# Eight consecutive tokens to a partition, in-partition prefix sums on GpSimd, and h made transposed

## The diff under test

Partition `p` now holds the eight consecutive tokens `8p` to `8p + 7` of each sequence, where it held tokens `p`, `128 + p` and so on. The prefix sums within a partition are seven additions on GpSimd a sequence, made in place in `wkv`; one product of the last sums with a strict triangle gives each partition the offset of all partitions below, for the whole sequence. GpSimd also adds the offsets and multiplies the denominator by `1 + exp(-q)`, which VectorE did out of PSUM. The products for u and g take the weights as the stationary side and 512 tokens at once, so h comes out transposed. A mix now has five stages with slots of their own, starting in two of every three slots from slot 1 to slot 23; 10 blocks go ahead instead of 8. `tail` shares memory with `x_t`, `half` and `quarter` with `vw`, `picked` with `pair`.

```diff
-    x_dram = x.rearrange("(t p) d -> p t d", p=P)
+    x_dram = x.rearrange("(s p t) d -> p s t d", p=P, t=TPS)   # TPS = 8
...
-        AHEAD = NB // 2
+        AHEAD = 10
...
-        mix_slot = [min(2 * m + 1, m + AHEAD + 1) for m in range(NB)]
+        mix_slots = []
+        for m in range(NB):
+            begin = m + m // 2 + 1
+            divide = begin + 5 if m % 2 and m < NB - 1 else begin + 4
+            mix_slots += [[begin, begin + 1, begin + 2, divide, divide + 1]]
...
-            for ch in range(2):
-                o = empty("sums", m, ch)
-                for t in range(TPB):
-                    tile_no = TPB * odd + t
-                    dst = o[:, t * P:(t + 1) * P]
-                    mm = pe.matmul(dst, tri[:], wkv[:, odd, ch, t, :], start=True, stop=tile_no == 0)
-                    if tile_no:
-                        before = wkv[:, odd, ch, 0, :] if tile_no == 1 else prior[:, PRIOR[tile_no - 2], ch, :]
-                        mm = pe.matmul(dst, ones[:], before, start=False, stop=True)
-                mm.then_inc(sum_mm, 1)
+        def sequence_offset(seq):
+            pe.wait_ge(prefix_d, 7 * seq + 7)
+            o = empty("off", seq)
+            pe.matmul(o[:, 0:2 * P].rearrange("p (c d) -> p c d", c=2), tri[:], wkv[:, (2 * seq + 1) % 4, :, TPB - 1, :],
+                      start=True, stop=True).then_inc(off_mm, 1)
...
             for kind, w in (("g", 1), ("u", 0)):
-                o = empty(kind, m)
-                for t in range(TPB):
-                    tok = slice(t * P, (t + 1) * P)
-                    mm = pe.matmul(o[:, tok], flipped[:, tok], w_sw[:, w * P:(w + 1) * P], start=True, stop=True)
-                mm.then_inc(uv_mm, 1)
-
-        def turn_h(m):
-            pe.wait_ge(h_d, m + 1)
-            flip(empty("ht", m), s_gate).then_inc(ht_mm, 1)
+                pe.matmul(empty(kind, m), w_sw[:, w * P:(w + 1) * P], flipped[:], start=True,
+                          stop=True).then_inc(uv_mm, 1)
...
-        def take_sum(m):      # ScalarE; take_h is gone too
-            act.copy(sum_kv[:], bank("sums", m, 1)).then_inc(sum_out, 1)
+        def take_offset(seq):
+            act.wait_ge(off_mm, seq + 1)
+            wait(act, share_d, 6 * seq)
+            o = bank("off", seq)
+            act.activation(offset[:, 0, :], o[:, 0:P], ACT.Copy, bias=CUM_EPS).then_inc(off_out, 1)
+            act.copy(offset[:, 1, :], o[:, P:2 * P]).then_inc(off_out, 1)
...
+        def prefixes(m):      # GpSimd, in place of the sums of tiles
+            buf = m % 4
+            pool.wait_ge(kv_d, m + 1)
+            done = prefix_steps(m - 1) if m else 0
+            for t in range(0 if m % 2 else 1, TPB):
+                below = wkv[:, buf, :, t - 1, :] if t else wkv[:, buf - 1, :, TPB - 1, :]
+                wait(pool, prefix_d, done)
+                pool.tensor_tensor(wkv[:, buf, :, t, :], wkv[:, buf, :, t, :], below, ALU.add).then_inc(prefix_d, 1)
+                done += 1
+        def divisors(m):      # GpSimd
+            buf = m % 4
+            shape = [P, TPB, P]
+            pool.wait_ge(off_out, 2 * (m // 2) + 2)
+            pool.tensor_tensor(wkv[:, buf, 0], wkv[:, buf, 0], offset[:, 0, None, :].broadcast_to(shape),
+                               ALU.add).then_inc(share_d, 1)
+            pool.wait_ge(share_d, 3 * m + 1)
+            pool.wait_ge(eq_d, 5 * m + 5)
+            pool.tensor_tensor(wkv[:, buf, 0], wkv[:, buf, 0], q_exp[:, buf], ALU.mult).then_inc(share_d, 1)
+            pool.tensor_tensor(wkv[:, buf, 1], wkv[:, buf, 1], offset[:, 1, None, :].broadcast_to(shape),
+                               ALU.add).then_inc(share_d, 1)
...
             for m in mixed(n, 2):
                 weigh_values(m)
+                prefixes(m)
+            for m in mixed(n, 3):
+                if m % 2 == 0:
+                    divisors(m)
             if cur:
                 pool.wait_ge(hot_d, 4 * n + 3)
             if second and n > -2:
                 deviation(n + 2)
                 normalise(n + 2)
+            for m in mixed(n, 3):
+                if m % 2:
+                    divisors(m)
...
-        def divisor(m):       # VectorE
-            dve.scalar_tensor_tensor(y[:], by_tile(bank("sums", m, 0)), CUM_EPS, q_exp[:, m % 2], ALU.add,
-                                     ALU.mult).then_inc(y_d, 1)
```

More of the change, by code:

```diff
@@ L237, in emit, with dram_rows, totalled @@
         order += [(1, m) for m in range(NB - AHEAD, NB)]
-        mix_slot = [min(2 * m + 1, m + AHEAD + 1) for m in range(NB)]
+        mix_slots = []
[3 more added lines that the diff above has]
+            mix_slots += [[begin, begin + 1, begin + 2, divide, divide + 1]]
         def rows_of(m):
             return slice(m * TPB, (m + 1) * TPB)
+        def dram_rows(dram, m):
+            return dram[:, m // 2, (m % 2) * TPB:(m % 2 + 1) * TPB, :]
         def mixed(n, stage):
-            return [m for m in range(NB) if mix_slot[m] + stage == n]
+            return [m for m in range(NB) if mix_slots[m][stage] == n]
         def mixed_by(n, stage):
-            return len([m for m in range(NB) if mix_slot[m] + stage <= n])
+            return len([m for m in range(NB) if mix_slots[m][stage] <= n])
+        def totalled(n):
+            return [m // 2 for m in mixed(n, 2) if m % 2]
         def schedule(body):
@@ L271, in stream_uses @@
                 cur, nxt, second = n >= 0, 0 <= n + 1 < SLOTS, n + 2 < SLOTS
-                uses += [("yt", m, 0) for m in mixed(n, 3)]
+                uses += [("yt", m, 0) for m in mixed(n, 4)]
                 if nxt:
@@ L276, in stream_uses @@
                     uses += [("down 1", n, j) for j in range(4)]
-                uses += [(kind, m, 0) for m in mixed(n, 3) for kind in ("g", "u")]
+                uses += [(kind, m, 0) for m in mixed(n, 4) for kind in ("g", "u")]
                 if nxt:
@@ L286, in stream_uses @@
                     uses += [("turn", n + 2, 0)]
-                uses += [("o", m, 0) for m in mixed(n, 3)]
-                uses += [("sums", m, j) for m in mixed(n, 2) for j in range(2)]
+                uses += [("o", m, 0) for m in mixed(n, 4)]
+                uses += [("off", seq, 0) for seq in totalled(n)]
                 uses += [("zt", m, 0) for m in mixed(n, 0)]
@@ L317, in taken_out @@
                 return qkv_out, 3 * m + j + 1
-            if kind == "sums":
-                return (sum_out, m + 1) if j else (y_d, 3 * m + 1)
-            return {"yt": yt_out, "g": silu_d, "u": h_d, "ht": ht_out, "o": mix_d, "zt": zt_out}[kind], m + 1
+            if kind == "off":
+                return off_out, 2 * m + 2
+            return {"yt": yt_out, "g": silu_d, "u": h_d, "o": mix_d, "zt": zt_out}[kind], m + 1
         twice = [P, TPB * GR, 2]
-        PRIOR = [0, 1, 2, 0, 1, 3]
         N_IDENT = 4
@@ L383, in body @@
                 if cur and order[n][0]:
-                    rows = rows_of(order[n][1])
+                    m = order[n][1]
                     sp.wait_ge(res_d, n + 1)
-                    sp.dma_start(out_dram[:, rows, :], x_all[:, rows, :]).then_inc(out_d, 16)
+                    sp.dma_start(dram_rows(out_dram, m), x_all[:, rows_of(m), :]).then_inc(out_d, 16)
             schedule(body)
@@ L471, in mix_out @@
                     tok = slice(t * P, (t + 1) * P)
-                    mm = pe.matmul(o[:, tok], flipped[:, tok], w_o[:], start=True, stop=True)
+                    mm = pe.matmul(o[:, tok], s_gate[:, tok], w_o[:], start=True, stop=True)
                 mm.then_inc(o_mm, 1)
@@ L535, in body @@
             def body(n, cur, nxt, second, odd):
-                for m in mixed(n, 3):
+                for m in mixed(n, 4):
                     turn_y(m)
@@ L565, in body @@
                     gates(n, 3)
-                for m in mixed(n, 3):
+                for m in mixed(n, 4):
                     mix_out(m)
-                for m in mixed(n, 2):
-                    running_sums(m)
+                for seq in totalled(n):
+                    sequence_offset(seq)
                 if cur:
@@ L636, in take_turned @@
                 act.copy(xs[:, odd, 0, :], bank("turn", m)).then_inc(xcp_d, 1)
-                wait(act, xlo_d, m)
+                wait(act, res_d, m - 2)
                 act.copy(x_t[:], bank("turn", m)).then_inc(xcp_d, 1)
@@ L642, in take_residual @@
                 act.wait_ge(up_mm, 4 * n + 4)
-                wait(act, res_d, n)
-                act.activation(flat(tail), flat(acc[:]), ACT.Copy, scale=0.5).then_inc(acc_out, 1)
+                act.wait_ge(xlo_d, min(n + 3, SLOTS))
+                act.activation(tail[:], flat(acc[:]), ACT.Copy, scale=0.5).then_inc(acc_out, 1)
             def rows_there(n):
@@ L753, in take_gate @@
                 act.wait_ge(uv_mm, 2 * m + 1)
[L754 to L760, removed]
+                wait(act, o_mm, m)
+                act.activation(s_gate[:], bank("g", m), ACT.Silu).then_inc(silu_d, 1)
             def body(n, cur, nxt, second, odd):
```

(44 more changed lines are left out.)

92 lines of the change are left out of this document (38 added, 54 removed).

## The computation

```python
x = x + 0.5 * ffn(layernorm(x))      # x: (8 sequences, 1024 tokens, 128), float32
x = x + attn(layernorm(x))
x = x + 0.5 * ffn(layernorm(x))

def attn(x):                         # all weights 128 wide
    q, k, v = split(rms_norm(x) @ w_qkv.T)
    w = exp(rms_norm(k));  kv = w * v
    w = cumsum(w, axis=1);  kv = cumsum(kv, axis=1)     # over the 1024 tokens
    y = sigmoid(rms_norm(q)) * kv / (w + 1e-6)
    u, g = split(y @ w_swiglu.T)
    return x + (u * silu(g)) @ w_out.T

def ffn(x):      # product-key experts: top 8 of 128 + 128 keys per head, 4 heads, 2048 experts
    ...          # similarities, two top-k and a third over sums, softmax
    return silu(x @ w_gate.T) * (x @ w_up.T) @ w_down.T + experts
```

## Baseline

| | before |
|---|---|
| median of 3 runs | 1629.46 us (1629.36 to 1629.51) |
| the profiled execution | 1627.54 us |
| its span | 1625.8 us |
| TensorE matmul (PE) busy | 1551.1 us, 95% |
| VectorE (DVE) busy | 1557.3 us, 96% |
| ScalarE (ACT) busy | 1056.3 us, 65% |
| GpSimd (POOL) busy | 424.2 us, 26% |
| chain that ended last, by engine | PE 55%, DVE 30%, issue 6%, ACT 3%, DMA 3% |
| DVE busy before 1600 us | 1552.62 us |
| four transposes of h a block (L407, 64 in all) | 9.7 us |
| GpSimd's sums of tiles (`prior`, L909) | 40 of 1210 ns and 8 of 728 ns |
| reciprocal on DVE (L1136) | 16 of 3345 ns |

### One profiled run, no edit

The page is one execution under the profiler, slowest core; times in us unless marked ns, Lnnn a source line. Parts: engine busy times, 40 slices in busy tenths (PEclk is TensorE's granted clock), DMA queues, the critical chain, the costliest instruction groups (busy, mean ns, idle before and its releaser), DMA issues.

```text
span 1625.8 us, 54606 instructions
## 1 busy us (share of the span) xinstructions
PE 1551.1 (95%) x21680; PEld 1400.6 (86%) x21680; DVE 1557.3 (96%) x6012; ACT 1056.3 (65%) x2852; POOL 424.2 (26%) x335
## 2 busy tenths in 40 slices
PE   2999999999999999999999999999999999999997
PEld 1788899888988988889888989889988998888987
DVE  5999999999999999999999999999999999999994
ACT  4467676666756666666675877778777855555631
POOL 4111222322123231232312234322432233111101
PEclk8999999999999999999999999999999999999999
DMA  6111101111101111001111011110111011111011
GB/s 181 28 28 28 28 2 28 28 28 28 28 3 35 28 35 28 22 15 28 35 28 34 8 22 35 28 34 2 28 35 28 8 28 34 34 35 34 14 26 37
DMA packets 34095, 48.60 MB, mean 30 GB/s; under 512 B 4528, under 2 KB 14896, under 8 KB 33712
## 3 DMA queue, kind: packets, MB, share of 16 engines
q1 hardware_dynamic: 33840, 45.11, 12.0%
HBM read 7.34 MB, written 4.19 MB: 7 GB/s over the span
## 4 chain that ended last, share of the span: by engine, by line
PE 55%; DVE 30%; issue 6%; ACT 3%; DMA 3%; SPq 2%; POOL 1%; POOLq 0%; DVEq 0%; ACTq 0%
PE acc L528 16%; PE gate L517 9%; DVE sg L1125 5%; PE stream L493 4%; PE stream L494 4%; PE stream L495 4%; DVE idx_y L980 3%; DVE hot_b L1115 3%; PE stream L431 3%; DMA vbd<-vw 2%; DVE cand_x L962 2%; DVE top_y L967 2%; DVE pos L1006 2%; DVE idx_x L976 2%; PE acc L532 2%
## 5 line engine op out<-in xcount | busy, mean ns | idle before, releaser
L528 PE MATMUL acc<-upw,sg 128*128 128x128 f32 x4096 | 485.8, 277 | 0.0
L528 PEld LDWEIGHTS acc<-upw,sg 128*128 128x128 f32 x4096 | 470.6, 193 | 2.2
L612 ACT ACTIVATE sg<-stream 128x512 f32<-128x512 f32 x512 | 305.6, 597 | 213.3 <-PE stream L495 186.4
L493 PE MATMUL stream<-xs,down 128*128 128x128 f16 x2048 | 351.2, 220 | 7.6 <-DVE x_all L1152 6.0
L494 PE MATMUL stream<-xs,down 128*128 128x128 f16 x2048 | 351.0, 219 | 0.0
L495 PE MATMUL stream<-xs,down 128*128 128x128 f16 x2048 | 351.0, 219 | 0.0
L1125 DVE TENSOR_TENSOR sg<-sg,gate 128x1024 f32<-128x1024 f32 x256 | 305.2, 1208 | 30.9 <-PE gate L517 30.9
L517 PEld LDWEIGHTS gate<-vbd,hot_b 128*128 128x128 f16 x8192 | 258.3, 99 | 45.1 <-DMA vbd<-vw 38.2
L517 PE MATMUL gate<-vbd,hot_b 128*128 128x64 f16 x8192 | 266.3, 194 | 30.5 <-DMA vbd<-vw 21.7
L1115 DVE TENSOR_TENSOR hot_b<-iota_b,b 128x4096 f16<-128x4096 f16 x128 | 292.4, 2304 | 0.0
L915 POOL TENSOR_TENSOR x_all<-x_all,tail 128x512 f32<-128x512 f32 x32 | 40.6, 1270 | 788.1 <-DVE hot_b L1115 759.6
(11 more groups left out here) (146 smaller groups left out, 2798.6 us busy)
## 6 DMA issues: line engine op xcount, KB each, us to landing
vbd<-vw SPq DMA_DIRECT2D x128, 192.0 KB, 3.8
vbd<-vw SPq DMA_DIRECT2D x128, 64.0 KB, 2.0
out<-x_all SPq DMA_DIRECT2D x16, 256.0 KB, 2.9
sg<-down_t SPq DMA_DIRECT2D x1, 1024.0 KB, 7.7
x_all<-x SPq DMA_DIRECT2D x1, 512.0 KB, 4.1
sg<-w_gu_t SPq DMA_DIRECT2D x1, 256.0 KB, 5.4
w_qkv<-w_qkv_t SPq DMA_DIRECT2D x1, 192.0 KB, 3.7
sg<-w_queries SPq DMA_DIRECT2D x1, 128.0 KB, 4.0
```

What stands on the lines that cost most here:

```text
L493: pe.matmul(o, down[:, 0, e], xs[:, odd, 0, tok], start=True, stop=False)
L528: pe.matmul(acc[:, t, :], sg[:, t % 2, a, :], upw[:, a, :], start=(a == 0), stop=False)
L612: act.activation(sg[:, t % 2, 4 * j:4 * j + 4, :].rearrange("p a t -> p (a t)"), bank(f"down {t}", m, j), ACT.Silu).then_inc(dn_out, 1)
```

## A guess before measuring

TensorE was taken to bound the slots with attention and VectorE the others. From 1629.5 us, 10.9 for VectorE's divisor operation and 20 of its idle time came off, start and tail unchanged: 1598 us, range 1586 to 1613.

## On the chip

About level: a run takes 0.29% more time than it did.

The kernel after takes 1632.09 us (median of 9 runs, 1630.13 to 1635.11); beside it the kernel before takes 1627.08 us (median of 9, 1624.77 to 1629.51). The ratio is 1.0029, 95% interval 1.0017 to 1.0040. The forecast was 1598 us, with 1586 to 1613 as the range.

What follows compares the result with a forecast made beforehand.

Steps and rivals of the forecast that it cites:

- TensorE sets the pace of the slots with attention: Slots with attention, 1100 to 1150 us: TensorE busy all 50 us, VectorE 48.5, so TensorE was taken as the bound there.
- 20 of VectorE's 29 us of idle time in mid-run come back: Between the first 50 us and 1600 us: less TensorE work a block, about 4 us, returns 20 us of VectorE's idle time.
- VectorE loses 10.9 us: On VectorE: the operation that made the divisor goes away, taking 10.9 us off the kernel's time.
- GpSimd's 71 us more are off the path unless they delay the normalised rows: On GpSimd: 48 operations, 61 us, and prefix steps for tile sums, 10 us, cost nothing unless rows for transposes come late.
- its slower case: In 28 attention slots GpSimd delays similarities and maxima by 1 us each, and its reads slow VectorE: 1638 us; slower 0.04.
- TensorE's net of minus 67 us: On TensorE: sums' products 57 us, transposes 9.7 and u and g perhaps 4 saved; offsets cost about 4; 4.2 a block.

## Review

### Why the prediction was wrong

The forecast was 1598 us: 10.9 us from a VectorE operation that goes away, and 20 us of VectorE's waits given back by TensorE, which loses some 67 us of work. Measured was 1632 us, 0.3% above the kernel before. The sum began from 1629.5 us, the median of three runs; nine gave 1627.1, so 2.4 us of the forecast's miss were hidden by that.

**Main cause.** VectorE set the pace in the kernel before, and the change did not shorten VectorE's own time: it took a 10.9 us operation off it and made others 11.1 us longer, by setting GpSimd to work beside them. With GpSimd's three new operations a block cut to one column, and every wait kept, VectorE's busy time fell from 1559.2 to 1548.6 us and the kernel from 1.0029 to 0.9948 of the kernel before, 13 us. With all of the work done, but in an order that keeps GpSimd's last operation off VectorE's pair sums (and with useless matmuls that fill TensorE's idle time), it took 1619.1 us, 0.9949, where the filling alone gave 0.9994. The other large term, 20 us of VectorE's waits given back, did not come at all: between 50 and 1600 us VectorE was idle for 29.3 us before and 30.0 after. TensorE's saving turned into idle time of its own, and with its lower clock that cost 5.7 us, by the run with the idle time filled.

**Step by step:**

- *TensorE sets the pace of the slots with attention.* Wrong, and the step that failed worst. It was read from a 50 us window in which TensorE was busy all of it and VectorE 48.5. But such a window counts the time in which instructions are in work and not what would follow if there were fewer. In the slots from 1040 to 1310 us VectorE waited once a slot, 1.4 to 2.0 us, at a slot's first gate product, and in the others once a block, mostly 0.8 to 1.1 us. Leaving nearly all of the running sums' products out of the kernel before, 416 matmul instructions, made it 0.45% slower (1.0031 to 1.0058), not 1% faster. TensorE then waited 19.6 us for VectorE's divisor and some 17 us for its residual, since the program fills a PSUM bank only after it was read.
- *20 of VectorE's 29 us of idle time in mid-run come back.* None came. VectorE's wait for the gates was 30.9 us before and 33.3 after, in both kernels one wait a block and two at the tail. It lies at a slot's start, and less work on TensorE elsewhere in the slot did not shorten it: in the kernel before, with the sums' products left out, it rose to 37.1 us. When the idle times were filled it fell to 23.0 us, and VectorE's idle time in all to 60.6 us from 68.5 before. So some 8 us is what the change could have had of the 20 with the clock kept up, and the lower clock took it away.
- *VectorE loses 10.9 us.* The size was right, but the sum counted it alone. The pair sums went from 13.3 to 21.1 us and the one-hots from 292.4 to 295.7.
- *GpSimd's 71 us more are off the path unless they delay the normalised rows.* The sum was near (66 us), partly by luck: the three new operations a block took 80.6 us for 61, some of them held up by one-hots, the prefix steps took 3.9 us more than the sums of tiles for 10, and an operation that the change doesn't touch (`rqk`) took 16.7 us less. The "unless" named the wrong way. The normalised rows were not late: TensorE's wait for them is one of 12.6 us at the start in both kernels. GpSimd's operations held up VectorE's that take both inputs from SBUF. The forecast had this as the second half of its slower case, without a price from a row; the trace of before had one, since nine one-hots were 0.17 to 0.39 us longer where they began while GpSimd added tiles, and a tenth 1.49 us longer beside a GpSimd product of 2.35 us.
- *TensorE's net of minus 67 us.* Its busy time fell by 43. The sums' 480 matmul instructions had been busy for 56.9 us (57 computed), and the eight offset products cost 5.4 us (4 expected), but u and g as 512-column products took 31.8 us against 32.1, so nothing of the 4 us. That makes some 61 us; the rest of the difference was not traced to its parts. Work stretched by the lower clock is in it.
- *The clock* was not in the forecast. The kernel before ran at 2.4 GHz without a break from 114 to 1550 us. After, one stretch of 3.4 us at 1.2 GHz lies at 250.5 us and six more between 440 and 1241 us, three of them 1.1 to 1.3 us after a TensorE idle time of 2.2 us, and three 0.4 to 0.7 us after two of 1.4 and 0.7 us. A group of three slots with two such stretches took 153.1 us and one without 150.6. After a stretch VectorE's wait for the gates was 2.4 to 2.5 us, without one 0.8. With 152 useless matmul instructions in the idle times, one stretch was left of seven between 200 and 1500 us and the kernel became 0.35% faster.
- *Input and output.* Rows of 4 KB in place of 512 bytes made the first load 3.4 us in place of 4.1, and the first one-hot began 1.4 us earlier (at 53.9 for 55.3 us). VectorE's idle time in the first 50 us is 18.1 us in both kernels.

What stays open is what sets off a stretch in some slots and not in others. The same wait of 2.2 us stands in all six groups of three slots (it ends at 440.4 and at 593.4 us, for instance), and the clock fell after only three. Between 200 and 1500 us the kernel before had four idle times of over 1.3 us on TensorE and no stretch, the kernel after 27 and seven. Filling the idle times took six of the seven stretches away, and leaving TensorE less work brought nine into the kernel before; but not each idle time brings one. Also open is why VectorE was idle for 60.6 us with the filling alone and for 68.1 and 68.8 us where its own operations had been made shorter as well.

### What to carry to other kernels

Before work is moved to GpSimd, look at what VectorE does at the moment it will run: here an operation of VectorE with both inputs in SBUF was held up for nearly the rest of a GpSimd operation over 128x512 or 128x256 elements that was in flight (0.97 us of 1.10), while maxima, searches and products with an input in PSUM were not; put GpSimd's work beside those. A busy share of 95% doesn't make an engine the bound: take work away from it alone, in the old kernel, before a forecast builds on the saving. And TensorE time saved in a kernel that another engine paces comes back as idle time, for which the clock may take more than it gave.

### What the runs showed of the hardware

- VectorE's pair sum (two inputs in SBUF, float32, 0.42 us) took 1.39 to 1.40 us, eight times of eight, when it began 0.15 to 0.17 us after a GpSimd operation of 1.27 us began; the one-hot (two inputs in SBUF, float16, 2.28 us) took 2.76 us when it began 0.67 us after one. Each was longer by what was left of GpSimd's operation, less some 0.13 us. GpSimd's operations took up to 3.46 us, for 1.28, beside a one-hot. None of VectorE's maxima and searches that began beside a GpSimd operation was longer than usual by over 0.02 us, nor any product with an input in PSUM. The Trainium skill, "SBUF — State Buffer", section "Who interferes with whom", says that a VectorE instruction with two SBUF inputs contends with a GpSimd instruction that reads SBUF; the traces agree for GpSimd's operations over 128x256 elements and more. The same page's "Summary: rules for kernel authors" says that in such a pair the second to issue is blocked until the first has finished. The eight pair sums agree, to 0.13 us; but in seven places GpSimd's operation is recorded as begun 0.06 to 0.07 us ahead of a one-hot, and there GpSimd's was the one that got longer (3.46 us), so that the recorded starts don't always tell who goes first.
- Not every GpSimd operation held VectorE up: beside those over 128x8 elements (1.6 to 3.8 us, of which 0.2 to 3.8 us were left), six pair sums, twelve of their second parts and eight one-hots took their usual time.
- TensorE's clock fell to 1.2 GHz after a single idle time of 1.9 to 2.2 us, or after two of 1.4 and 0.7 us that ended within 1.6 us of each other, in a kernel in which it was 93% busy; after most idle times of this length it did not fall. The Trainium skill, "TensorE: Matmul & The Clock Gate", Part 1, says that the clock goes by how busy TensorE has been, and that its two levels are 1.2 and 2.4 GHz; the granted shares of 0.50 and 1.00 agree.
- A float32 product of 128x512 (two instructions, 31.8 us for 32 of them, 0.99 us each) takes as long as four of 128x128 (32.1 us for 128): long float32 products saved nothing.
